# Row projection of a pre-norm block: four neighbouring tokens per partition, one wide row store, the norm's last step on ScalarE, and a residual added two tiles behind

## The edit

In `mix` a partition takes four neighbouring tokens (token 4p + j of the block, where it was token 128j + p), so loads move 4 KB of consecutive addresses per partition. The sum and the normalised rows go to one tile `rowt` in the order of `rows_dram` and are stored with one DMA of 8 KB per partition. VectorE computes only a scale and a shift; ScalarE applies them. Every other weight chunk is split by VectorE in place of GpSimd. The order of TensorE's and ScalarE's work within a block is changed. In `experts` the biases are loaded from ScalarE's queue at the start of the stage, and VectorE's first rows no longer wait for them; there are more buffers; and in pass two the residual sum of tile s is done at tile s + 2.

```diff
-        x_v = x.rearrange("b (c j p) d -> (b c) p j d", p=P, j=TILES)
-        y_v = y_dram.rearrange("(n j p) d -> n p j d", p=P, j=TILES)
-        rows_v = rows_dram[0:B * T, :].rearrange("(n j p) (h d) -> n p j h d", p=P, j=TILES, h=2)
+        x_v = x.rearrange("b (c p j) d -> (b c) p j d", p=P, j=TILES)
+        y_v = y_dram.rearrange("(n p j) d -> n p j d", p=P, j=TILES)
+        rows_v = rows_dram[0:B * T, :].rearrange("(n p j) d -> n p j d", p=P, j=TILES)
...
             for n in range(NB):
...
-                sp.wait_ge(x1_made, 2 * n + 2)
-                sp.dma_start(rows_v[n, :, :, 1, :], x_in[:, n % XB, :, :]).then_inc(x1_stored[n % XB], 16)
...
                 sp.wait_ge(xn_made, n + 1)
-                sp.dma_start(rows_v[n, :, :, 0, :], xn[:, n % 2, :, :]).then_inc(xn_stored[n % 2], 16)
+                sp.dma_start(rows_v[n, :, :, :], rowt[:, n % 2, :, :]).then_inc(rows_stored[n % 2], 16)
...
         @block.gpsimd
...
-                for c in range(RAWS + 2 * n, min(RAWS + 2 * n + 2, CHUNKS)):
+                for c in range(RAWS + 2 * n, min(RAWS + 2 * n + 2, CHUNKS), 2):
                     split(c)
...
         @block.scalar
...
+            def normalise(n):
+                act.wait_ge(scale_made, n + 1)
+                for j in range(TILES):
+                    last = nc.scalar.activation(rowt[:, n % 2, j, 0:C], rowt[:, n % 2, j, C:2 * C], ACT.Identity,
+                                                scale=rstd[:, n % 2, j:j + 1], bias=shift[:, n % 2, j:j + 1])
+                last.then_inc(xn_made, 1)
...
                 if 1 <= n <= NB:
-                    copy_turned(xt)
+                    normalise(n - 1)
+                for c in range(RAWS + 2 * n, min(RAWS + 2 * n + 2, CHUNKS)):
+                    split(c)
                 if n >= 2:
                     act.wait_ge(away_made, n - 1)
                     nc.scalar.activation(ratio[:, :], away[:, :], ACT.Exp).then_inc(ratio_made, 1)
                 if 1 <= n <= NB:
-                    act.wait_ge(routed, n)
-                    act.wait_ge(logits_turned, n - 1) if n > 1 else None
-                    nc.scalar.activation(by_expert[:, :], ps_r[0:E, :], ACT.Identity,
-                                         bias=br_sb[:, 0:1]).then_inc(by_expert_made, 1)
+                    copy_turned(xt)
                 if n + 2 < NB:
                     act.wait_ge(mixed, 2 * n + 4)
                     copy_turned(yt)
-                for c in range(RAWS + 2 * n, min(RAWS + 2 * n + 2, CHUNKS)):
-                    split(c)
+                if 1 <= n <= NB:
+                    act.wait_ge(routed, n)
+                    if n > 1:
+                        act.wait_ge(logits_turned, n - 1)
+                    nc.scalar.activation(by_expert[:, :], ps_r[0:E, :], ACT.Identity,
+                                         bias=br_sb[:, 0:1]).then_inc(by_expert_made, 1)
...
         @block.vector
...
-                    for j in range(TILES):
-                        last = ts(xn[:, n % 2, j, :], x_in[:, u, j, :], mv[:, j, 0:1], rstd[:, j:j + 1],
-                                  ALU.subtract, ALU.mult)
-                    last.then_inc(xn_made, 1)
+                    stt(out=shift[:, n % 2, :], in0=mv[:, :, 0], scalar=-1.0, in1=rstd[:, n % 2, :],
+                        op0=ALU.mult, op1=ALU.mult).then_inc(scale_made, 1)
+                for c in range(RAWS + 2 * n + 1, min(RAWS + 2 * n + 2, CHUNKS), 2):
+                    split(c)
+                if normal:
+                    dve.wait_ge(scale_made, n + 1)
...
         @block.tensor
...
             for n in range(NB + 2):
-                if 1 <= n <= NB:
-                    pe.wait_ge(xn_made, n)
-                    turn(xn[:, (n - 1) % 2, :, :])
                 if n + 1 < NB:
                     mix_heads(n + 1)
                 if 1 <= n <= NB:
-                    route(n - 1)
+                    pe.wait_ge(xn_made, n)
+                    turn(rowt[:, (n - 1) % 2, :, 0:C])
                 if n >= 2:
                     count(n - 2)
                 if n + 2 < NB:
                     turn_y(n + 2)
                 if 1 <= n <= NB:
+                    route(n - 1)
                     turn_logits(n - 1)
...
-LISTS = 8
-ROWBUFS = 6
+LISTS = 12
+ROWBUFS = 8
 ZBUFS = 4
+YBUFS = 4
+LAG = 2
...
             for s in range(LISTS):
                 load(s)
-            for bias, to, width in ((b1, b1_sb, F), (b2, b2_sb, C)):
-                sp.dma_start(to[:, :, :].rearrange("p e n -> p (e n)"),
...
+            for bias, to, width in ((b1, b1_sb, F), (b2, b2_sb, C)):
+                act.dma_start(to[:, :, :].rearrange("p e n -> p (e n)"),
...
-            dve.wait_ge(biases_in, 32)
             es = experts_at(dve, expert_of, 0)
             low_rows(0)
+            dve.wait_ge(biases_in, 32)
             add_bias(0, es[0])
...
-                add_rows(s, es[s % 2])
+                add_second_bias(s, es[s % 2])
+                if s < PASS_TILES:
+                    add_rows(s)
+                elif s >= PASS_TILES + LAG:
+                    add_rows(s - LAG)
...
+            for s in range(TILE_COUNT - LAG, TILE_COUNT):
+                add_rows(s)
```

More of the change, by code:

```diff
@@ L919 @@
 RAWS = 4
-XB = 3
+YB = 3
+XB = 2
 def mix(nc, x, y_dram, wc, wr, br, w1, w2, tile_numbers, w_sb, row_of, expert_of, rows_dram, list_dram):
@@ L940, in mix @@
         raw = sb("w_raw", [P, RAWS, WCH])
-        y_in = sb("y_in", [P, XB, TILES, C])
+        y_in = sb("y_in", [P, YB, TILES, C])
         x_in = sb("x_in", [P, XB, TILES, C])
-        xn = sb("xn3", [P, 2, TILES, C])
+        rowt = sb("rowt", [P, 2, TILES, 2 * C])
         yt = sb("yt", [P, CC, TB])
@@ L948, in mix @@
         mv = sb("mv3", [P, TILES, 2])
+        shift = sb("shift3", [P, 2, TILES])
         var = sb("var3", [P, TILES])
-        rstd = sb("rstd3", [P, TILES])
+        rstd = sb("rstd3", [P, 2, TILES])
         tmp = sb("tmp3", [P, TILES])
@@ L957, in mix @@
         pattern = sb("pattern", [P, P, WORDS], I32)
-        empty = sb("empty", [P, 2 * C])
-        lane = sb("lane", [P, 1])
+        lane = sb("lane", [P, TILES])
         ids = sb("ids", [P, NT])
@@ L985, in mix @@
         numbers_in = sem("numbers_in")
-        y_loaded = [sem(f"y_loaded{u}") for u in range(XB)]
+        y_loaded = [sem(f"y_loaded{u}") for u in range(YB)]
         x_loaded = [sem(f"x_loaded{u}") for u in range(XB)]
-        x1_stored = [sem(f"x1_stored{u}") for u in range(XB)]
-        xn_stored = [sem(f"xn_stored{u}") for u in range(2)]
+        rows_stored = [sem(f"rows_stored{u}") for u in range(2)]
         raw_in = [sem(f"raw_in{u}") for u in range(RAWS)]
         w_hi_made = sem("w_hi_made3")
-        w_lo_made = sem("w_lo_made3")
+        w_lo_made = [sem(f"w_lo_made3{u}") for u in range(2)]
         rows_turned = sem("rows_turned")
@@ L1000, in mix @@
         table_step = sem("table_step")
+        scale_made = sem("scale_made")
         xn_made = sem("xn_made3")
@@ L1039, in load_y @@
             def load_y(n):
-                sp.dma_start(y_in[:, n % XB, :, :], y_v[n, :, :, :]).then_inc(y_loaded[n % XB], 16)
+                sp.dma_start(y_in[:, n % YB, :, :], y_v[n, :, :, :]).then_inc(y_loaded[n % YB], 16)
             def load_x(n):
@@ L1046, in load_chunk @@
                 if c >= RAWS:
-                    sp.wait_ge(w_lo_made, c - RAWS + 1)
+                    sp.wait_ge(w_lo_made[c % 2], (c - RAWS) // 2 + 1)
                 to = raw[:, c % RAWS, :]
@@ L1064, in _ @@
             load_y(2)
-            load_x(2)
             for n in range(NB):
+                if n + YB < NB:
+                    sp.wait_ge(rows_turned, units(n, False) + 2)
+                    load_y(n + YB)
                 if n + XB < NB:
-                    sp.wait_ge(rows_turned, units(n, False) + 2)
-                    load_y(n + XB)
-                sp.wait_ge(x1_made, 2 * n + 2)
-                sp.dma_start(rows_v[n, :, :, 1, :], x_in[:, n % XB, :, :]).then_inc(x1_stored[n % XB], 16)
+                    sp.wait_ge(x1_made, 2 * n + 2)
+                    load_x(n + XB)
                 for c in range(RAWS + 2 * n, min(RAWS + 2 * n + 2, CHUNKS)):
@@ L1074, in _ @@
                 sp.wait_ge(xn_made, n + 1)
-                sp.dma_start(rows_v[n, :, :, 0, :], xn[:, n % 2, :, :]).then_inc(xn_stored[n % 2], 16)
[L1076 to L1080, removed]
+                sp.dma_start(rows_v[n, :, :, :], rowt[:, n % 2, :, :]).then_inc(rows_stored[n % 2], 16)
             for u in range(2):
-                sp.wait_ge(xn_stored[u], 16 * (NB // 2))
+                sp.wait_ge(rows_stored[u], 16 * (NB // 2))
         @block.gpsimd
@@ L1088, in _ @@
             nc.gpsimd.memset(ones_b[:, :], 1.0).then_inc(masks_made, 1)
-            nc.gpsimd.memset(empty[:, :], 0.0).then_inc(masks_made, 1)
-            pool.wait_ge(masks_made, 3)
+            pool.wait_ge(masks_made, 2)
             for out, src in ((above_f, ones_f), (above_b, ones_b)):
@@ L1097, in split @@
```

(96 more changed lines are left out.)

## The program it belongs to

```python
x = x + attention(layernorm(x))                     # ends with y @ Wc
xf = layernorm(x).reshape(-1, 256)
topk_w, topk_idx = top_k(xf @ Wr + br, 2)
topk_w = softmax(topk_w, axis=-1)
gate = sum(one_hot(topk_idx, 8) * topk_w[..., None], axis=1)
h = relu(einsum('th,ehf->etf', xf, W1) + b1[:, None, :])
y = einsum('etf,efh->eth', h, W2) + b2[:, None, :]
x = x + einsum('te,eth->th', gate, y)
```

## Baseline

| what | us |
|---|---|
| median of 3 executions (2842.01 to 2845.98) | 2845.3 |
| the profiled execution's own time | 2852.25 |
| its span in the trace | 2850.5 |
| TensorE busy, share of the span | 2452.6, 86% |
| VectorE busy | 2109.7, 74% |
| ScalarE busy | 1468.5, 52% |
| GpSimd busy | 764.9, 27% |

### Its profile

One profiled execution on the slowest core, in us unless ns is written; L12 is line 12 of the kernel. 1 busy time (PEld: TensorE's weight loads), 2 busy tenths in 40 slices (PEclk: granted clock), 3 DMA queues, 4 the chain that ended last, 5 costly groups with the idle time before them and its releaser, 6 DMA issues. The chain is left out here.

```text
span 2850.5 us, 49091 instructions
## 1 busy us (share of the span) xinstructions
PE 2452.6 (86%) x15842; PEld 1383.1 (49%) x15842; DVE 2109.7 (74%) x5168; ACT 1468.5 (52%) x2478; POOL 764.9 (27%) x1056
## 2 busy tenths in 40 slices
PE   6785389999999989999999999998777449999998
PEld 6664133333343333333333333332355238887887
DVE  3886599889888787878879988970266637766766
ACT  2442047767777666767767777776532112222222
POOL 1444011011011010011011111101177635555554
PEclk8887579999999897989989999997888679999999
DMA  3674922144044043044044134000487133333332
GB/s 141 231 245 172 131 31 38 29 59 51 16 61 60 8 58 48 16 60 58 8 62 59 23 43 60 8 7 8 164 221 196 55 97 112 110 109 90 110 106 84
DMA packets 170132, 231.21 MB, mean 81 GB/s; under 512 B 71715, under 2 KB 127397, under 8 KB 163248
## 3 DMA queue, kind: packets, MB, share of 16 engines
q1 hardware_dynamic: 145920, 169.45, 29.2%
q0 software_dynamic: 22640, 56.39, 6.6%
q10 hardware_dynamic: 1344, 2.45, 0.2%
HBM read 140.12 MB, written 89.93 MB: 81 GB/s over the span
## 5 line engine op out<-in xcount | busy, mean ns | idle before, releaser
L763 ACT ACTIVATE prob<-ps_s 128x512 f32<-128x512 f32 (+5 forms) x1620 | 1079.1, 714 | 546.7 <-PE ps_s L857 543.7
L784 DVE TENSOR_REDUCE maxes<-ps_m 128x2 f32<-128x1024 f32 x768 | 914.1, 1221 | 133.3 <-PE ps_m L892 130.5
L892 PE MATMUL ps_m<-k_st,q_st 48*128 48x512 f32 (+3 forms) x2560 | 621.3, 453 | 114.3 <-DMA v_sb<-v_dram 55.5
L857 PE MATMUL ps_s<-q_st,k_st 50*128 50x512 f32 (+3 forms) x2560 | 620.8, 420 | 71.2 <-ACT prob L763 54.6
L875 PE MATMUL ps_o<-prob,v_sb 128*17 128x512 f32 (+3 forms) x5120 | 631.6, 567 | 3.9 <-issue 2.7
L741 POOL TENSOR_SCALAR_AFFINE_SELECT prob<-prob 128x256 f32<-128x256 f32 x512 | 203.3, 406 | 1511.4 <-ACT prob L763 1382.0
L892 PEld LDWEIGHTS ps_m<-k_st,q_st 48*128 48x128 f32 x2560 | 284.8, 197 | 584.9 <-DVE maxes L784 259.3
L788 DVE CUSTOM_DVE_ANT_0 junk<-ps_m,causal 128x128 f32<-128x128 f32 (+3 forms) x1024 | 453.1, 485 | 78.9 <-PE ps_m L892 76.9
L857 PEld LDWEIGHTS ps_s<-q_st,k_st 50*128 50x128 f32 x2560 | 326.2, 195 | 300.4 <-ACT prob L763 223.8
L1650 ACT ACTIVATE h_hi<-ps_turned 128x512 fp32r<-128x512 f32 x142 | 85.0, 599 | 247.2 <-PE ps_turned L1749 126.0
L875 PEld LDWEIGHTS ps_o<-prob,v_sb 128*17 128x17 f32 x5120 | 87.5, 97 | 179.5 <-issue 148.1
(11 more groups left out here) (182 smaller groups left out, 2997.2 us busy)
## 6 DMA issues: line engine op xcount, KB each, us to landing
parts_dram<-parts SPq DMA_DIRECT2D x64, 512.0 KB, 3.4
q_st<-parts_dram SPq DMA_DIRECT2D x96, 256.0 KB, 15.5
k_st<-parts_dram SPq DMA_DIRECT2D x96, 256.0 KB, 17.3
v_dram<-v_out SPq DMA_DIRECT2D x16, 544.0 KB, 5.3
v_sb<-v_dram SPq DMA_DIRECT2D x16, 544.0 KB, 25.5
xin<-in_L_attn_x SPq DMA_DIRECT2D x16, 512.0 KB, 5.7
y_dram<-y_sb SPq DMA_DIRECT2D x64, 128.0 KB, 2.0
y_in<-y_dram SPq DMA_DIRECT2D x16, 512.0 KB
```

Of the source, the lines that this page charges most:

```text
L763: last_exp = nc.scalar.activation(prob[:, at:at + n, lo:TB], bank[:, 0:n, lo:TB], ACT.Exp, scale=DH ** -0.5)
L784: return nc.vector.tensor_reduce(maxes[:, 2 * pair:2 * pair + 2, qt, kc], bank[:, :, :], AX.X, ALU.max)
L857: mm = nc.tensor.matmul(ps_s[k % 2][:, i, lo:TB], k_st[half(h % 2, ROWS), w % BUFS, h // 2, kt * P:(kt + 1) * P], q_st[half(h % 2, ROWS), ...
L892: mm = nc.tensor.matmul(ps_m[slot][:, i, 0:wide], q_st[half(i, STACK), w % BUFS, pair, qt * P:(qt + 1) * P], k_st[half(i, STACK), w % BUFS ...
```

## On the chip

New time over old: 1.0195, so slower.

| | before | after |
|---|---|---|
| median of 10 executions, us | 2851.2 | 2908.92 |
| lowest to highest | 2837.67 to 2871.33 | 2892.43 to 2925.81 |
| the profiled execution's own time | 2852.25 | 2902.03 |
| its span | 2850.5 | 2900.3 |

The ratio after to before is 1.0195, with a 95% interval of 1.0156 to 1.0233: the kernel became slower by about 2%.

What follows compares the result with a forecast made beforehand. The prediction took GpSimd's stream as nearly the bound of the row projection's blocks. Its terms, 15 + 8 + 4 - 1 = 26 us gained, gave about 2820 us, between 2797 and 2837.

Steps and rivals of the forecast that it cites:

- the gain in the row projection: Row projection loop: moving one split to VectorE shortens a block to about 12.6 us, 15 us less over some 14 blocks.
- I don't see the DMA engines binding the loop: Row projection loop: the wider DMAs save descriptors, but DMA was not expected to limit the loop; no size given.
- GpSimd's stream is thus nearly the bound: Row projection: GpSimd waits only 1.33 us of a 13.65 us block, so its work nearly sets the block time.
- The rival named: Row projection: the norm on ScalarE lengthens the ring, a block takes 15.2 us, the time is 2855 us; chance of slower 0.08.
- The start of the experts: Start of the experts: biases issued about 10 us earlier, at the stage's start, let VectorE begin sooner; 8 us gained.
- The seam: Between the experts' two passes: two tiles of lag hide most of TensorE's 4.1 us of waiting; 4 us gained.
- The end: End of the experts: two residual sums now trail the last tile; 1 us lost.

## Afterwards

### Why the prediction was wrong

The prediction was 2820 us (2797 to 2837), faster with a chance of 0.84. The kernel came out 2% slower, 2908.92 us against 2851.2.

**The main cause.** The change moved ScalarE's cast of the weight chunks (which makes the high part of the expert weights) from the end of its block to a place ahead of its exponential, and it issues those chunks only when ScalarE has finished the norm, behind the wide store and the block's two loads. They land 7.3 us after issue at the median, and ScalarE waits for them 133.7 us in all, where it had waited 4.2 us; VectorE's gate and TensorE's next turns wait behind it. A block of the row projection went from 13.66 to 19.27 us and the stage from 262.5 to 334.3 us. With nothing changed but the chunks' issue, one block earlier, the wait was 0.6 us, the stage 254.9 us and the time 0.7% below the kernel before (ratio 0.9929, 0.9893 to 0.9965). With the casts put back to the end of the block and the loads left late, the ratio was 0.993 as well. With the casts alone moved forward in the old kernel, it was 1.0068 (1.0026 to 1.0109).

**The step that failed** was the gain in the row projection, "about 12.6 us per block, 1 us less over some 14 blocks, 15 us", while in the runs a block became 5.6 us longer and the stage 71.8 us longer. The sum compared the work of GpSimd and VectorE per block and put ScalarE's wait for the chunks at nothing: it never followed ScalarE's new order, though the diff shows the casts, which wait for a load, passing the exponential. It is also where "I don't see the DMA engines binding the loop" misled. On average they are far from full, with a share of 0.42 in the stage. But in the 8.7 us from the chunks' issue to their landing in one block the share was 0.79, and in the 8.2 us after it 0.01: the block's 2 MB of stores and loads moved just while ScalarE waited behind them, and the average over the stage doesn't show it.

**"GpSimd's stream is thus nearly the bound" was wrong on its own account.** Its wait of 1.33 us per block looked like the only slack. With the chunks early and one split less on GpSimd, its split time fell by 12.1 us in 140 us of the stage and its wait for VectorE's slots grew by 10.7 us; a block still took 13.62 us, against 13.66 before. GpSimd followed a ring through the other engines (a chain of waits that leads from one block into the next), and a small wait alone didn't show that it was the bound. Whether it was one of several bounds before is open, for no run moved the split alone.

**The rival named was near, with the wrong part in it.** It said that the norm on ScalarE, ahead of the exponential, would lengthen the ring to 15.2 us per block and 2855 us. The place was right, the part mostly wrong: the norm takes 2.06 us per block, and with it still on ScalarE and the chunks loaded early the kernel was faster than before. The wait for chunks beside it took 9 to 12 us. The norm had a share through the chunks, whose issue now follows it: from a block's cast to the next issue of chunks it took 11.1 us (median), against 7.5 us in the old kernel with the casts moved forward alone.

**The start of the experts was right.** 8 us was the estimate for issuing the biases early; VectorE began 9.0 us earlier after the stage's start (14.1 us after it, against 23.1). In the old kernel with the casts moved, where this start is unchanged, it was 21.7 us, so the gain is 7.5 to 9.0 us. It belongs to the earlier load and the later wait for the biases together.

**The seam was right in direction, wrong in size.** Between the two passes of the experts, two tiles of lag were to bring 4 us. TensorE's idle time in the 60 us around the seam fell by 1.4 us (5.8 to 4.4). In the other runs it was 6.7 us with the old experts and 4.4 and 4.7 us with the new. The wait for the late rows that held VectorE there for 3.95 us no longer shows, and a wait of 4.80 us for TensorE's next result took most of its place; what held TensorE then is not named by the trace.

**The end cost more than estimated.** From TensorE's last matmul to the end of the span it was 7.8 us before and 9.9 us after (2890.4 to 2900.3): 2.1 us lost against 1 estimated, for the two residual sums that now trail the last tile. All in all the experts gained 4.9 us in the two profiled executions, where 8 + 4 - 1 = 11 had been counted. With one execution of each, 4.9 and 11 can't be told apart: the old experts took 556.2 us and, in the old kernel with the casts moved, 562.1 us; the new ones took 551.2, 548.5 (chunks early) and 551.1 us (casts last).

### What to carry to other kernels

When a change reorders an in-order engine's program, look first for operations that wait for a load, and ask what now stands behind them: a cast at the end of a block hides the whole landing of its data, and the same cast ahead of a value that the ring needs exposes it. Then trace when that load is issued and behind which transfers, and read the DMA engines' share in that stretch and not over the stage; issuing it one block earlier was an edit of the load order alone and turned a 2% loss into a 0.7% gain. And an engine that shows little waiting need not be the bound: take work from it on paper only if something else in the ring also gets shorter.

### What the runs showed that was not expected

The chunks, 256 KB each, took 4.0 to 9.4 us to land after the change (median 7.3); in the block shown 2 MB were issued just ahead of them on the same queue. The Trainium skill, "DMA: Bandwidth & Descriptors", section "Queues, rings and completion order", says that each DMA engine takes up a ring's descriptors in their order; the late landing is in line with it, but no run moved the store off that queue to test it. With two stores of 512 KB in place of the wide one, in the old kernel with the casts moved, the landing was no shorter (median 8.4 us to the cast), so the wide store as such isn't what made it long.

The block of 13.6 us stayed with the chunks early. In the kernel before, VectorE and ScalarE both stop in every block (48.1 and 36.5 us in ten blocks). By the program they wait there for TensorE's results, whose rows end 2.5 to 3.8 us earlier in ten blocks; the profile's views name the releaser only as "remote". The trace's semaphore events settle it: TensorE's signal for the counting comes 3.4 to 3.8 us after the end of its row (2222.69 against 2218.98 in one block), so VectorE did wait for TensorE, which was behind what its rows show. With the chunks early such waits of up to 6.3 us are still there. The Trainium skill, "Perfetto Trace Analysis", section "Tensor Engine Instruction (MATMUL, LD_WEIGHTS)", says that TensorE's end times in a profile are a model and no measurement; these late signals are in line with it. Whether TensorE worked or stood in those 3.4 to 3.8 us no run shows, and what sets the 13.6 us stays open.

The unchanged first two stages took 2031.9, 2014.7, 2027.2, 2029.2 and 2015.4 us in the five profiled executions (before, after, chunks early, casts last, casts first in the old kernel), with a mean granted clock of 0.90, 0.92, 0.91, 0.91 and 0.92 of full speed. The two shortest belong to the kernels with the longest row projection, which runs later in the program. Five executions are too few to call that a rule, but it's why the spans differ by 49.8 us where the changed stages differ by 71.8 - 4.9 = 66.9.
